# A graph layer's first microseconds: encoder blocks on two queues, edge lists on GpSimd's queue, conv and lin weights after two encoder tiles

**Trace summary.** How to read it: one execution, slowest core, us unless ns; L and a number is a source line. 1 busy time by engine, 2 the same in 40 slices (tenths; PEclk the granted TensorE clock), 3 DMA queues, 4 the chain that set the end, 5 groups by cost and what they waited for, 6 DMA issues and landing times.

```text
span 1495.8 us, 18980 instructions
## 1 busy us (share of the span) xinstructions
PE 1332.4 (89%) x6831; PEld 1129.6 (76%) x6831; DVE 865.3 (58%) x1804; ACT 621.2 (42%) x907; POOL 467.8 (31%) x345
## 2 busy tenths in 40 slices
PE   3699999999999999999989995289999944999996
PEld 3588777778888888888868884268888844999985
DVE  4466378866666534555235444556776646767662
ACT  2233355556565545545334333123233220555562
POOL 0000056555564556666323331111221201122111
PEclk9799999999999999999999996589999965999999
DMA  4444366777876676777443532513323223688884
GB/s 154 139 159 151 120 204 187 204 200 236 237 231 197 197 204 197 218 225 203 129 154 125 172 106 77 160 43 99 126 91 98 74 82 126 202 239 255 258 251 77
DMA packets 85114, 246.92 MB, mean 165 GB/s; under 512 B 16294, under 2 KB 31432, under 8 KB 85034
## 3 DMA queue, kind: packets, MB, share of 16 engines
q1 hardware_dynamic: 46736, 139.86, 28.3%
q0 software_dynamic: 20624, 69.53, 19.4%
q10 hardware_dynamic: 17674, 36.48, 6.5%
HBM read 181.90 MB, written 63.93 MB: 164 GB/s over the span
## 4 chain that ended last, share of the span: by engine, by line
PE 71%; DVE 10%; issue 7%; DMA 6%; ACT 3%; POOL 1%; ACTq 0%; POOLq 0%; SPq 0%; DVEq 0%
PE acc L2193 9%; PE acc L2194 9%; PE acc L2196 9%; PE acc L2372 2%; PE acc L2373 2%; PE mB L2088 2%; PE acc L2374 2%; PE mB L2087 2%; PE tp L2074 2%; DMA kv_sb<-in_L_gnn_wenc_dram 2%; DMA kv_sb<-in_L_gnn_lin_weight_dram 1%; PE mB L2276 1%; PE mB L2278 1%; PE mB L2277 1%; PE tp L2362 1%
## 5 line engine op out<-in xcount | busy, mean ns | idle before, releaser
L2193 PE MATMUL acc<-W,xh_all 128*128 128x512 f32 x800 | 322.2, 403 | 0.0
L2194 PE MATMUL acc<-W,xh_all 128*128 128x512 f32 x800 | 314.5, 393 | 0.0
L2196 PE MATMUL acc<-W,xl_all 128*128 128x512 f32 x800 | 248.7, 392 | 0.0
L678 POOL DMA_INDIRECT W<-h_d,edge_cols x170 | 167.8, 987 | 171.4 <-PE mB L2088 128.7
L667 POOL TENSOR_TENSOR xl_all<-raw,xh_all 128x1024 fp32r<-128x1024 f32 x50 | 120.1, 2403 | 307.1 <-ACT xh_all L1672 301.7
L1009 DVE SCALAR_TENSOR_TENSOR W<-W,edge_cols 128x500 fp32r<-128x500 f32 x170 | 114.3, 736 | 115.3 <-ACT W L1739 115.1
L2196 PEld LDWEIGHTS acc<-W,xl_all 128*128 128x128 f32 x800 | 151.3, 189 | 32.8
L2193 PEld LDWEIGHTS acc<-W,xh_all 128*128 128x128 f32 x800 | 152.3, 190 | 31.2 <-issue 1.0
L2194 PEld LDWEIGHTS acc<-W,xh_all 128*128 128x128 f32 x800 | 152.3, 190 | 30.1 <-issue 0.5
L1739 ACT ACTIVATE W<-W,edge_cols 128x500 fp32r<-128x500 f32 x170 | 106.5, 703 | 103.0 <-PE mB L2088 101.2
L924 DVE TENSOR_TENSOR W<-wraw,W 128x1024 fp32r<-128x1024 f32 x48 | 74.6, 1564 | 44.0 <-ACT W L1635 43.9
(11 more groups left out here) (403 smaller groups left out, 2998.6 us busy)
## 6 DMA issues: line engine op xcount, KB each, us to landing
wraw<-in_L_ffn_w_dram SPq DMA_DIRECT2D x32, 512.0 KB
raw<-xT_d SPq DMA_DIRECT2D x30, 512.0 KB, 3.6
za<-in_L_ffn_w_dram SPq DMA_DIRECT2D x16, 512.0 KB
zn<-in_L_ffn_w_dram SPq DMA_DIRECT2D x16, 512.0 KB
xT_d<-ot ACTq DMA_DIRECT2D x10, 512.0 KB, 2.6
qT_d<-ot ACTq DMA_DIRECT2D x10, 512.0 KB, 5.0
kT_d<-ot ACTq DMA_DIRECT2D x10, 512.0 KB, 4.2
raw<-kT_d SPq DMA_DIRECT2D x10, 512.0 KB, 4.7
```

Source lines behind the costliest of these rows:

```text
L678: nc.gpsimd.indirect_dma_start(rows_at(v, k).bitcast(F32), None, h2_d[:, :], bass.IndirectOffsetOnAxis(ap=src_t[:, c:c + 1].bitcast(U32), ...
L2193: pe.matmul(to, xh[u][:, xk], slot_hi(s, 512 * h, 512 * h + 512), start=k == 0, stop=False)
L2194: pe.matmul(to, xh[u][:, xk], slot_lo(s, 512 * h, 512 * h + 512), start=False, stop=False)
L2196: last = pe.matmul(to, xl[u][:, xk], slot_hi(s, 512 * h, 512 * h + 512), start=False, stop=k == KD - 1)
```

**Old kernel.**

| what | value |
| --- | --- |
| median of three runs | 1496.81 us |
| the profiled execution | 1497.37 us |
| its span in the profile | 1495.8 us |
| TensorE (PE) busy | 1332.4 us, 89% |
| VectorE (DVE) busy | 865.3 us, 58% |
| ScalarE (ACT) busy | 621.2 us, 42% |
| GpSimd (POOL) busy | 467.8 us, 31% |
| chain that ended last | PE 71%, DVE 10%, issue 7%, DMA 6% |

**Reference program.**

```python
def gnn(x, edge_index, edge_weight, wenc, benc, wdec, bdec, conv_weight, lin_weight):
    h = sigmoid(x @ wenc.T + benc)          # wenc: 500 x 1024
    h2 = h @ conv_weight                    # 500 x 500
    src, dst = edge_index                   # 21250 edges
    agg = segment_sum(h2[src] * edge_weight[:, None], dst, num_segments=1250)
    hout = agg + h @ lin_weight.T
    return hout @ wdec.T + bdec

xn = layernorm(x)
x = x + gnn(xn, stack([src, dst]), edge_weight, ...) + mix(xn[None], ...)[0]
x = x + ffn(layernorm(x)[None], ...)[0]
```

**Modification.**

`after` puts the second and fourth encoder block on ScalarE's DMA queue, at the very start, and leaves the first and third on SyncE's. The nine loads of the edge lists go from ScalarE's queue to GpSimd's. SyncE loads the third tile of x between the conv and the lin blocks. VectorE norms the second tile ahead of the last two encoder splits, and splits conv and lin only after the first tile's sum and the third tile's norm. ScalarE and TensorE follow the same order; TensorE turns lin inside the second tile's encoding, and the first `turn_h` comes after the first half of it. The first tile's sigmoid gets another buffer, `edge_cols`.

```diff
-        sig = [za[:, 1, 512 * u:512 * u + EMB] for u in range(2)]
+        sig = [edge_cols[:, 0:EMB], za[:, 1, 512:512 + EMB]]
...
             load_x_tile(0)
-            for n in range(2):
+            for n in (0, 2):
                 sp.dma_start(unit_in[n][0:RE, :], wenc[n * RE:(n + 1) * RE, :]).then_inc(unit_loaded[n], 16)
             load_x_tile(1)
-            for n in range(2, 4):
-                sp.dma_start(unit_in[n][0:RE, :], wenc[n * RE:(n + 1) * RE, :]).then_inc(unit_loaded[n], 16)
...
+            load_x_tile(2)
             for n in range(2):
                 sp.wait_ge(unit_turned, n + 3)
...
             for t in range(2, T):
-                load_x_tile(t)
+                if t > 2:
+                    load_x_tile(t)
...
+            pool.wait_ge(edge_step, PADS_SET)
+            for n, v in enumerate((src, dst, edge_weight)):
+                to = edge_in[:, 256 * n:256 * n + 256]
...
+                pool.dma_start(to[:, 0:P], v[0:P * P].rearrange("(p e) -> p e", e=P)).then_inc(edges_loaded, 16)
...
             x_low(0)
+            norm_x(1)
             wenc_low(2)
             wenc_low(3)
-            norm_x(1)
+            x_low(1)
+            enc_sum(0)
+            norm_x(2)
             conv_low(0)
             conv_low(1)
             for n in range(4):
                 lin_low(n)
-            norm_x(2)
-            x_low(1)
-            enc_sum(0)
...
         def _(act):
+            for n in (1, 3):
+                act.dma_start(unit_in[n][0:RE, :], wenc[n * RE:(n + 1) * RE, :]).then_inc(unit_loaded[n], 16)
             act.wait_ge(edge_step, PADS_SET)
...
                 if t >= 2:
                     act.wait_ge(h_turned, t - 1)
-                else:
+                elif t == 1:
                     act.wait_ge(unit_turned, 6)
...
             wenc_high(3)
+            x_high(1)
+            x_out(1)
+            sigmoid(0)
             conv_high(0)
             conv_high(1)
             for n in range(4):
                 lin_high(n)
-            x_high(1)
-            x_out(1)
-            sigmoid(0)
...
             encode(0, range(4))
-            turn_lin(0)
-            turn_lin(1)
             turn_x(1)
             encode(0, range(4, 8)).then_inc(e_ready, 1)
-            turn_lin(2)
-            turn_lin(3)
             for t in range(1, T):
-                turn_h(t - 1)
+                if t > 1:
+                    turn_h(t - 1)
                 encode(t, range(4))
+                if t == 1:
+                    turn_h(0)
+                    turn_lin(0)
+                    turn_lin(1)
                 if t + 1 < T:
                     turn_x(t + 1)
                 encode(t, range(4, 8)).then_inc(e_ready, 1)
+                if t == 1:
+                    turn_lin(2)
+                    turn_lin(3)
                 conv_lin(t - 1)
```

More of the change, by code:

```diff
@@ L663, in _ @@
                            allow_small_or_imprecise_dtypes=True).then_inc(iota_ready, 1)
+            pool.wait_ge(edge_step, PADS_SET)
+            for n, v in enumerate((src, dst, edge_weight)):
+                to = edge_in[:, 256 * n:256 * n + 256]
+                to = to if n == 2 else to.bitcast(I32)
+                pool.dma_start(to[:, 0:P], v[0:P * P].rearrange("(p e) -> p e", e=P)).then_inc(edges_loaded, 16)
+                pool.dma_start(to[0:R2, P:2 * P], v[P * P:P * (P + R2)].rearrange("(p e) -> p e", e=P)).then_inc(
+                    edges_loaded, 16)
+                if REM:
+                    pool.dma_start(to[R2:R2 + 1, P:P + REM], v[P * (P + R2):E_].rearrange("(p e) -> p e", p=1)).then_inc(
+                        edges_loaded, 16)
             def split_low(n):
```

**Estimate beforehand.** The prediction took input arrival and TensorE's order as the bound up to about 58 us, then TensorE itself. Savings of 6.5 + 8.6 = 15.1 us less 4 gave 11 us, to 1486 us, between 1477 and 1495.

**After the run.** Run time went down by 0.82%.

The changed kernel takes 1485.87 us (median of four runs, 1485.01 to 1486.82) against 1496.91 us before in the same comparison: a ratio of 0.9918, 95% interval 0.9889 to 0.9947. The medians are 11.0 us apart. The means of the same runs are 12.3 us apart (one of the four runs before took 1503.34 us), and it is to these that the ratio belongs.

A forecast was written before the change was run, and what follows sets the result against it.

The forecast's parts named there:

- TensorE bounds the kernel from the first full turn on: Loop: after about 58 us TensorE is the bound, busy 12.20 us per tile's turn; savings ahead reach the end nearly whole.
- TensorE's wait for the first lin block: TensorE before the first full turn: turning lin blocks later, once they should have landed, saves 6.5 us.
- The second tile's half encoding fills TensorE's 8.6 us wait for the sigmoid: TensorE before the first full turn: half the second tile's encoding stands where TensorE idled for the sigmoid, saving 8.6 us.
- Two queues for the encoder blocks bring little: Encoder block loads: a second queue probably lands on the same DMA engines, so little gain was expected.
- The larger gain of up to 8 us: Encoder block loads: if the second queue used other engines, up to 8 us more of waits could go, giving 1478 us.
- Some 4 us are given back: Before the second full turn: encoding some 2 us later and 2 us of new idle time reduce the gain by 4 us.
- 2 us were put for the second tile's norm: VectorE: this norm ahead of the last two encoder splits, with x behind an encoder block, may start encoding some 2 us later.
- the prediction's way to a slower end: Second tile's x, queued behind encoder blocks, holds VectorE; splits come about 10 us late: 1505 us; slower by over 0.5%: 0.05.
- where 2 us were put: Before the second full turn: VectorE still owes another norm, put at 2 us of new idle time.
- The sum: Whole kernel: savings of 15.1 us less 4 us given back make 11 us, to 1486 us.

**Why the prediction was right, and which step was not.**

The main cause of the measured gain, 11.0 us by the medians: the second tile, and with it the first tile's sum and sigmoid, no longer stand behind the landing of the lin weights in the programs of TensorE, ScalarE and VectorE. With the work on the conv and lin weights put back to its old place on these three engines, and all else of the change kept, the kernel took 1493.74 us, and the loop's first full turn (the second `turn_h` on TensorE) came at 66.89 us in place of 59.48 us: 7.4 of the 12.9 us by which the change had brought it forward were lost. With the third tile's load and norm put back as well it came at 68.57 us and the kernel took 1496.92 us, against 1498.57 us for the kernel before beside it.

- **TensorE bounds the kernel from the first full turn on, so a gain ahead of it reaches the end.** This held in the main. The first full turn came at 59.48 us in place of 72.34 us, 12.9 us earlier, the next stage 13.2 us earlier, and the profiled span ended 10.9 us earlier. By the means of the runs the gain is 12.3 us.
- **TensorE's wait for the first lin block, 6.5 us, goes, as the block is turned later.** It went, and with it the wait of 0.8 us for the second block.
- **The second tile's half encoding fills TensorE's 8.6 us wait for the sigmoid.** The wait went, but this step failed as a reason. With `turn_h(0)` put back ahead of that half, TensorE waited only 1.83 us and the time was 1486.12 us. In the kernel before, the half could have filled little of it: it needs the second tile's low split, which came at 55.99 us, 1.1 us before the sum that the sigmoid waited for. Both were late because of what stood ahead of them: the lin splits on ScalarE and VectorE, which waited for the last lin block (turned at 48.79 us), and on VectorE the third tile's norm of 4.8 us between these splits and the second tile's low split. The norm alone does no harm: moved back ahead of the low split, with the lin splits left behind it, it cost nothing (1486.52 us). The two waits thus hung on one thing, the place of the lin weights, and were read as two terms.
- **Two queues for the encoder blocks bring little.** Right for the time: moved alone, with the edge lists, the queues gave 1496.53 us against 1498.95 us, a ratio of 0.9991 whose interval holds 1, and without them the new order alone took 1486.67 us. They do bring the start of encoding forward, by 3.0 us when moved alone, which the prediction's sum puts at nothing. The larger gain of up to 8 us that it allowed for, should the second queue use other DMA engines, did not come. The DMA view of the kernel after, 0 to 60 us in slices of 1.5 us (share in tenths, then GB/s), bears on this:

```profile
DMA  0698983333333336585333333357310297789047
GB/s 0 123 330 322 294 223 126 128 128 134 131 131 131 125 136 265 224 269 228 127 125 124 129 126 129 124 209 281 127 41 0 71 371 273 270 352 380 30 49 300
```

  From 9 to 22.5 us both queues hold encoder blocks, and the share stays at 3 tenths and the rate at 125 to 136 GB/s. In the kernel before, one queue alone moved conv and lin blocks from 30 to 36 us at a share of 0.33 and 117 GB/s. The Trainium skill gives a reason in "DMA: Bandwidth & Descriptors", section "Why a DMA increments its semaphore by 16 and not by 1": a transfer issued by SyncE or ScalarE runs on the largest number of engines up to 16 that divides its slowest dimension on both sides, and on the lowest-numbered ones. By that page 125 rows run on 5 of 16, an estimate of 0.31, whichever of the two issues them; the trace agrees with 0.33.
- **Some 4 us are given back.** The size was about right, the parts were not. Encoding started 0.7 us later (31.02 us against 30.29 us) where 2 us were put for the second tile's norm. In this kernel the norm cost more, 3.7 us: with the queues moved alone, and the norm behind the encoder splits, encoding started at 27.32 us. The 3.0 us that the queues brought paid for most of it, and with the old queues the norm in its new place cost nothing (30.30 us). The x of the second tile held VectorE for only 0.30 us ahead of that norm (at 23.95 us), where the prediction's way to a slower end had some 10 us. TensorE's new waits, from the start of encoding to the first full turn, are 0.6, 0.8 and 2.1 us, 3.5 us together where 2 us were put; the largest is not for a norm but for the split of the first tile's turned result, which now stands behind the lin splits on VectorE.
- **The sum.** Waits of 6.5 + 0.8 + 8.6 = 15.9 us became 3.5 us, which is 12.4 us; less the later start of 0.7 us this is 11.7 us. The other 1.2 us of the 12.9 us is TensorE's own work between the two points, which the prediction did not count: it was busy for 26.14 us before, at a granted clock of 0.80, and for 24.97 us after, at 0.85.

That the forecast of 1486 us met the measured 1485.87 us so closely is partly luck. The front gave 12.9 us in place of 11 us, for the terms above; and it is the median before, 1496.91 us from four runs between 1495.74 and 1503.34 us, that makes the gain 11.0 us. In later runs on one chip the kernel before took 1498.95 us (median of 13 runs), and three kernels beside it (the new order with the old queues, and the changed kernel with one call moved back on VectorE or on TensorE) took 1486.12 to 1486.67 us, 12.3 to 12.8 us less. Whether the end loses some 2 us of the front's gain is thus not settled.

**What to carry to other kernels.**

Where several engines run their programs in order, the place of a late load in each program decides what waits for it; put all the work that needs it, on every engine, behind the work that doesn't, and look at what the releaser of a wait was itself behind before counting two waits as two gains. A single call that looks misplaced may sit in slack: moving either one back cost no measurable time here, and moving the whole group back on three engines cost about 8 us. Before loads are spread over queues, look at the share of the DMA engines while they run and at the shape of the transfer: here blocks of 125 rows ran at a share of a third with one queue and with two, while the stretch with tiles of 128 rows in flight reached 0.90.

**What the runs showed of the hardware that was not expected.**

The granted clock gives and takes some microseconds in stages that the change doesn't touch. The first product of the expert stage, over all its 256 instructions (min/median/max ns, first and last start in us), before and after:

```profile
L2372 PE MATMUL acc<-xh_all,W x256: 274/283/581, 1272.1 to 1471.9; 128*128 128x256 f32 x128
```

```profile
L2380 PE MATMUL acc<-xh_all,W x256: 274/283/583, 1256.8 to 1461.0; 128*128 128x256 f32 x128
```

From first to last this is 199.8 us before and 204.2 us after, and the windows around it show granted clocks of 0.98 and 0.95, with 1384 matmuls in both:

```profile
1270.00:1484.00 214.00, 211.55 (x1384) 193.72 (x1384) 137.14 (x208) 116.79 (x154) 37.38 (x28) 0.98 0.77 222
```

```profile
1255.00:1473.00 218.00, 215.89 (x1384) 198.07 (x1384) 136.96 (x208) 116.55 (x154) 38.29 (x28) 0.95 0.77 219
```

So 15.3 us of lead at the start of the stage had become 10.9 us at its end. This doesn't follow the change: with the one norm moved back the stage took 199.7 us from first to last (1260.8 to 1460.5 us), and with the lin weights put back 202.6 us. Nor is it simply lost: the kernel after, the one with the old queues and the two with one call moved back began the stage between 1256.8 and 1261.3 us and ended it between 1460.5 and 1461.3 us, so that a late start was followed by a shorter stage. One execution of each shows this; what set the clock in each case wasn't tried.
